# Attention with 16 heads: normalisers of four tiles by two products with constants, and earlier weight scales

### What is the reference?

```python
def layer(x, W_K, W_Q, W_V, W_O, factors, bias):       # x (1, 2048, 256), 16 heads of 128
    n = layernorm(x)
    k, q, v = (einsum('ihd,bpd->biph', W, n) for W in (W_K, W_Q, W_V))
    scores = einsum('biph,biqh->biqp', k, q)            # causal mask: -1e10 above the diagonal
    attn = softmax(masked(scores) / sqrt(128), axis=-1)
    z = einsum('biqp,biph->biqh', attn, v)
    x = x + einsum('df,bqf->bqd', W_O, flat(z))
    return x + einsum('btd,rde->bte', layernorm(x), factors) / sqrt(8) + bias
```

### What was edited?

The table z_up (eight memsets of GpSimd in the prologue, four columns a group) goes. In its place the power of two of each pair is an immediate: one scalar_tensor_tensor over four columns becomes two tensor_scalar over two columns each, one for the wide pair and one for the narrow pair, and each counts on out_scale_ready. For the weights prepared in head 0 (those of head 2) the maxima, their way out and their way in move from slots 3, 4, 5 to 5, 6, 7; for the other heads they stay. The scales move from slot 10 to 9, the halves of W_Q and W_K from 11 to 10, those of W_V and W_O from 13 to 11.

```diff
-    AMAX_SLOT, MAXIMA_OUT_SLOT, MAXIMA_IN_SLOT, SCALES_SLOT, WQK_SLOT, WVO_SLOT, LOAD_SLOT = 3, 4, 5, 10, 11, 13, 15
+    AMAX_SLOT, SCALES_SLOT, WQK_SLOT, WVO_SLOT, LOAD_SLOT = 3, 9, 10, 11, 15
...
+    def maxima_slot(g, lag):
+        return weights_slot(g, AMAX_SLOT + lag + 2 * (head_of(g) == 0))
...
-        z_up = sb("z_up", [P, 4, 4], F32)
...
-                if weights_slot(g, MAXIMA_OUT_SLOT):
+                if maxima_slot(g, 1):
                     maxima_to_dram(head_of(g) + 2)
-                if weights_slot(g, MAXIMA_IN_SLOT):
+                if maxima_slot(g, 2):
                     maxima_from_dram(head_of(g) + 2)
...
-            for q in range(4):
-                for narrow, pair in enumerate((wide_pair(q), narrow_pair(q))):
-                    nc.gpsimd.memset(z_up[:, q, 2 * narrow:2 * narrow + 2], 1.0 / z_down(pair)).then_inc(z_up_ready, 1)
...
             def accumulate(q, narrow):
...
-                dve.wait_ge(out_scale_ready, q + 1)
+                dve.wait_ge(out_scale_ready, 2 * q + 1 + narrow)
...
                 dve.wait_ge(rec_done, q + 1)
-                if q == 0:
-                    dve.wait_ge(z_up_ready, 8)
-                v.scalar_tensor_tensor(out_scale[:, q % 4, :], row_rec[:, :], c_out[:, head_of(4 * q) % 3:head_of(4 * q) % 3 + 1],
-                                       z_up[:, q % 4, :], ALU.mult, ALU.mult).then_inc(out_scale_ready, 1)
+                for narrow, pair in enumerate((wide_pair(q), narrow_pair(q))):
+                    at = slice(2 * narrow, 2 * narrow + 2)
+                    v.tensor_scalar(out_scale[:, q % 4, at], row_rec[:, at], c_out[:, head_of(4 * q) % 3:head_of(4 * q) % 3 + 1],
+                                    1.0 / z_down(pair), ALU.mult, ALU.mult).then_inc(out_scale_ready, 1)
...
-                if weights_slot(g, AMAX_SLOT):
+                if maxima_slot(g, 0):
                     head_amax(head_of(g) + 2)
```

More of the change, by code:

```diff
@@ L323, in preln_attention_ffn @@
         rec_done = sem("rec_done")
-        z_up_ready = sem("z_up_ready")
         out_scale_ready = sem("out_scale_ready")
```

### Where does the old version spend its time?

How to read it: one execution, slowest core, us unless ns; L and a number is a source line. 1 busy time by engine, 2 the same in 40 slices (tenths; PEclk the granted TensorE clock), 3 DMA queues, 4 the chain that set the end, 5 groups by cost and what they waited for, 6 DMA issues and landing times.

```text
span 1168.9 us, 23483 instructions
## 1 busy us (share of the span) xinstructions
PE 1109.1 (95%) x8859; PEld 780.8 (67%) x8859; DVE 873.8 (75%) x1849; ACT 763.4 (65%) x1113; POOL 644.7 (55%) x383
## 2 busy tenths in 40 slices
PE   5889999999999999999999999999999999999877
PEld 3457657676666767676676776767676676767656
DVE  5667767777787777778787777778777777777767
ACT  2667666666767666676767667766766776665651
POOL 4445656556556555655555556565564655554452
PEclk8989999999999999999999999999999999999999
DMA  3388789886878888787877878868788777786862
GB/s 130 68 159 157 140 165 158 139 154 132 147 147 142 148 137 156 143 153 132 142 150 148 149 142 155 136 134 152 144 150 147 132 139 135 133 139 118 138 109 80
DMA packets 586912, 162.95 MB, mean 139 GB/s; under 512 B 576560, under 2 KB 582832, under 8 KB 586800
## 3 DMA queue, kind: packets, MB, share of 16 engines
q1 hardware_dynamic: 586800, 161.45, 76.3%
HBM read 16.65 MB, written 2.13 MB: 16 GB/s over the span
## 4 chain that ended last, share of the span: by engine, by line
PE 71%; DVE 12%; issue 6%; ACT 5%; DMA 4%; POOL 2%; SPq 0%; POOLq 0%; DVEq 0%; ACTq 0%
PE m_ps L556 11%; PE z_ps L649 8%; PE s_ps L619 8%; PE z_ps L651 8%; PE z_ps L650 8%; PE s_ps L621 8%; PE s_ps L620 8%; PE m_ps L565 5%; DVE out_scale L1029 4%; DMA ptw_lo<-p_lo 3%; DVE acc L1004 2%; ACT prob L820 2%; PE o_ps L667 2%; PE o_ps L669 2%; PE o_ps L668 2%
## 5 line engine op out<-in xcount | busy, mean ns | idle before, releaser
L486 POOL TENSOR_TENSOR p_lo<-prob,p_hi 128x1280 f16<-128x1280 f32 (+15 forms) x256 | 573.5, 2250 | 480.9 <-ACT p_hi L812 480.9
L820 ACT ACTIVATE prob<-s_ps,exp_bias,c_score 128x1280 f32<-128x1280 f32 (+15 forms) x256 | 322.6, 1260 | 173.2 <-DVE exp_bias L995 173.2
L812 ACT CAST p_hi<-prob 128x1280 f16<-128x1280 f32 (+15 forms) x256 | 280.0, 1094 | 2.1
L619 PE MATMUL s_ps<-k_hi,q_hi 128*128 128x512 f16 (+3 forms) x640 | 223.4, 349 | 9.3 <-ACT prob L820 7.8
L649 PE MATMUL z_ps<-ptw_hi,v_hi 128*128 128x256 f16 x832 | 224.8, 270 | 6.7 <-DMA ptw_lo<-p_lo 6.7
L985 DVE TENSOR_REDUCE half_max<-s_ps 128x1 f32<-128x1024 f32 x128 | 156.1, 1220 | 100.1 <-PE s_ps L621 100.1
L650 PE MATMUL z_ps<-ptw_lo,v_hi 128*128 128x256 f16 x832 | 224.9, 270 | 0.0
L620 PE MATMUL s_ps<-k_lo,q_hi 128*128 128x512 f16 (+3 forms) x640 | 223.3, 349 | 0.0
L651 PE MATMUL z_ps<-ptw_hi,v_lo 128*128 128x256 f16 x832 | 221.5, 270 | 0.0
L621 PE MATMUL s_ps<-k_hi,q_lo 128*128 128x512 f16 (+3 forms) x640 | 220.8, 349 | 0.0
L556 PE MATMUL m_ps<-xt,w_hi 128*128 128x512 f16 x480 | 123.2, 379 | 0.1
(11 more groups left out here) (120 smaller groups left out, 1870.1 us busy)
## 6 DMA issues: line engine op xcount, KB each, us to landing
w_raw<-in_weights SPq DMA_DIRECT2D x16, 512.0 KB, 4.6
maxima<-weight_maxima SPq DMA_DIRECT2D x15, 256.0 KB, 4.1
acc<-in_L_attn_x SPq DMA_DIRECT2D x4, 512.0 KB, 6.3
f_part<-in_L_ffn_factors SPq DMA_DIRECT2D x8, 256.0 KB, 3.7
ptw_hi<-p_hi SPq DMA_TRANSPOSE x128, 4.1
ptw_lo<-p_lo SPq DMA_TRANSPOSE x128, 4.0
ptn_hi<-p_hi SPq DMA_TRANSPOSE x128, 3.1
ptn_lo<-p_lo SPq DMA_TRANSPOSE x128, 2.7
```

Source lines behind the costliest of these rows:

```text
L486: nc.gpsimd.tensor_tensor(out=p_lo[:, at], in0=prob[:, at], in1=p_hi[:, at], op=ALU.subtract).then_inc(p_lo_ready, 1)
L619: mm(s_ps[:, b0 + b, 0:w], q_hi[:, hp, tq], k_hi[:, hp, ks], start=True, stop=False)
L812: nc.scalar.copy(p_hi[:, at], prob[:, at]).then_inc(p_hi_ready, 1)
L820: nc.scalar.activation(prob[:, row_columns(g)], s_ps[:, :, :].rearrange("p b n -> p (b n)")[:, b0 * BANK:b0 * BANK + w], ACT.Exp, bias=exp ...
```

### How long did it take before?

| what | value |
|---|---|
| time, median of three | 1171.93 us |
| the profiled execution's own time | 1170.65 us |
| its span | 1168.9 us |
| TensorE matmuls busy | 1109.1 us (95%) |
| VectorE busy | 873.8 us (75%) |
| ScalarE busy | 763.4 us (65%) |
| GpSimd busy | 644.7 us (55%) |
| out_scale (L1029), 64 instructions | 53.5 us, mean 836 ns, median 223 ns, longest 3637 ns |
| amax (L870), VectorE idle before it, for the DMA of w_raw | 3.4 us, once, at 57.20 us |
| granted TensorE clock, mean | 0.985 |

### What was predicted before the run?

The prediction took the matrix engine, busy for 95% of the span, to bound the kernel. Its terms summed as 1172 + 30 - 3 = 1199 us, less some overlap: 1196 us, range 1164 to 1207.

### What happened to the run time?

Change in run time: +5.2%.

The change makes the kernel slower: 1232.89 us (median of 4, 1229.94 to 1234.63) against 1172.16 us, ratio 1.0519, 95% interval 1.0493 to 1.0545, that is 60.7 us.

The account below looks back on a forecast made before the run.

Parts of the forecast that it names:

- A tensor_scalar on a few values waits for GpSimd like the old product: VectorE's out_scale products ahead of the split of z: the new form still waits, so nothing of the 20.4 us is won.
- In slot 9 the second product is caught, about 2.0 us in 15 heads, 30 us: Slot 9: the second product, level with p_lo, is held 3.6 us; TensorE loses about 2.0 us in 15 heads, 30 us.
- The earlier scales and weight halves fill queues with slack; I count zero: Scales and weight halves moved to earlier slots: they fill queues with slack and change the time by zero.
- The later amax gives back 3 us, of the 3.4 us that VectorE idled: Later amax for head 2's weights: takes off 3 of the 3.4 us that VectorE idled for them.
- The strongest way to the other side, 1149 us, if the product does not wait: Rival: tensor_scalar on two values doesn't wait for GpSimd; 20.4 and 3 us go, 1149 us; any gain over 0.2% had 0.28.

### Why was the prediction wrong?

The prediction was 1196 us, range 1164 to 1207; 1232.89 us was measured. The direction and the kind of loss were right; one of the two losses, the larger, was left out.

The main cause of the measured outcome: VectorE's products for out_scale are held until GpSimd's p_lo ends. Before, that happened in slot 1 of each head but the first, and three times at the end; now it also happens in slot 9 (in 15 heads more) and in slot 13 (in 14 more). TensorE, which is the bound, then stands still because z_hi comes late. Its waits for z_hi rose from 20.4 us to 82.5 us. With the product cut into single columns, which are not held, and all else of the change kept, the time was 1151.85 us: the whole loss went, and most of the 20.4 us too.

- **A tensor_scalar on a few values waits for GpSimd like the old product.** Right. It was read off one row of the prologue, where a product of four values took 0.24 in place of 0.17 us and ended just behind GpSimd. After the change, products of two values took up to 3641 ns (median 228); 50 of the 128 were held, and each of these ended 0.02 to 0.03 us behind an instruction of GpSimd. The Trainium skill, "SBUF — State Buffer", "Who interferes with whom", states that a VectorE instruction with two SBUF inputs contends with a GpSimd one that reads SBUF, and that `tensor_scalar` can enter a two-port mode that contends as well; the held rows of both forms agree. The Trainium skill, "VectorE: DVE Perf Modes", "Mode 2×_2P — use both read ports for one tensor", asks for an outermost non-unit dimension that is even, or odd and equal for source and destination. A product of two columns has an even one and a product of one column has none; that those of two were held and none of 256 of one column was fits this. No run here shows the mode itself.
- **In slot 9 the second product is caught, about 2.0 us in 15 heads, 30 us.** Right. The second product started 0.05 us behind p_lo and took 3.56 us, and the typical head took 2.06 us more from slot 9 to 13. The two products alone, with every slot as before, cost 27.1 us, as some heads of before had lost time in that stretch already.
- **The earlier scales and weight halves fill queues with slack; I count zero.** This is the step that failed. It holds for the scales and the halves of W_Q and W_K in the heads behind the first. It does not hold for the halves of W_V and W_O: moving them from slot 13 to 11 gave ScalarE 1.4 us back just ahead of p_hi, so p_lo started 0.13 us ahead of the normalisers and no longer 1.28 us behind. Each of the 14 heads that prepare weights lost 2.4 us or more. With those halves alone put back in slot 13 the kernel took 1196.25 us, 36 us less; the moved slots alone, with the old product, cost 33.2 us. That p_hi follows these halves in ScalarE's queue, and that the normalisers of slot 13 had only 1.28 us of room, was to be read in the trace of before. So was the collision itself: in head 14, where no weights are prepared, p_lo led the old product of slot 13 by 0.12 us, the product took 2.98 us and TensorE idled 1.86 us. The prediction checked the margin of slot 9 and not that of slot 13.
- **The later amax gives back 3 us, of the 3.4 us that VectorE idled.** Near in size, in part by luck. TensorE's long wait for the exponentials there shrank from 5.6 to 2.4 us, with one of 1.2 us new behind it, and the 6.9 us at a granted clock of 0.51 that came with the long wait were gone: up to slot 9 of head 0 the kernel became 4.0 us shorter. Left out was what stands behind it: the maxima come back from DRAM later, the scales that need them are a slot earlier, and TensorE idled 1.16 us behind VectorE's wait for them. With single columns head 0 lost 4.1 us of the 4.4 us won; how much of that is due to the maxima stays open.
- **The strongest way to the other side, 1149 us, if the product does not wait.** This did not happen with two columns, but the price was near: with products that do not wait the kernel took 1151.85 us, 2.9 us above it.

The sum, with the missing term: 1172 + 30 - 3 + 36 = 1235 us, against 1232.89. The traces add up to the 60.7 us the same way: 4.0 us less up to slot 9 of head 0, 25.7 us more from slot 9 to 13 over all heads, 37.1 us more from 13 to 17, and 1.9 us more in the rest.

### What carries over to other kernels?

A tiny VectorE instruction can be the dearest of its queue. Where the longest of a group is many times its median, as here 3641 ns against 228, lay GpSimd's timeline beside it and compare the ends. List the margins of every place where the two meet before moving any work on a third engine: making an engine faster just ahead of GpSimd's input brings GpSimd's work forward, into the instruction that used to slip past. Heads that leave that work out, like the last two here, show what will happen without it. Better than keeping the margin is a form that does not contend at all; here four products of one column (0.58 us) beat two of two (0.36 us, or 3.69 us when held).

### What did the hardware show that was not expected?

- The margin is some hundredths of a microsecond. Where a product started 0.03 to 0.04 us ahead of GpSimd's p_lo (once in each of five traces) it was held, 3.64 us in the kernel before; where it started 0.087 us ahead or more it took its usual 0.22 us.
- The hold lasts for the whole GpSimd instruction, 3.56 us for a product of two values, although the single columns beside a running p_lo took 0.20 us each.
- The same tensor_scalar, with the same scalar operands, is held with two columns and not with one. In the kernel of single columns 186 products ran wholly inside an instruction of GpSimd, none for longer than 0.215 us.
- An idle time of TensorE can cost more than itself. In the kernel before TensorE idled 5.63 us early in head 0; towards the end of that the granted clock fell, and it read 0.51 over 6.9 us. With 2.42 us of idle time in that place, after the change, it read 1.00.
